# Weighted pass: the column numbers loaded in two halves instead of one group

**Profile.** One profiled execution on the slowest core, in us unless ns is written; L12 is line 12 of the kernel. 1 busy time (PEld: TensorE's weight loads), 2 busy tenths in 40 slices (PEclk: granted clock), 3 DMA queues, 4 the chain that ended last, 5 costly groups with the idle time before them and its releaser, 6 DMA issues. The chain is left out here.

```text
span 4314.9 us, 68089 instructions
## 1 busy us (share of the span) xinstructions
PE 2838.0 (66%) x12218; PEld 2144.1 (50%) x12219; DVE 1800.0 (42%) x4757; ACT 433.3 (10%) x704; POOL 2733.7 (63%) x2866
## 2 busy tenths in 40 slices
PE   7556585556755568666777777665566756664697
PEld 3444444444444444444556666544444456554574
DVE  4222252222522225344453333322222666667874
ACT  2000020000200002000021111110000111111334
POOL 3777757777677776777737777257775277774000
PEclk9777797777977779778779999877768888887799
DMA  6222222222222222222212222022222145453340
GB/s 170 55 55 56 56 85 55 55 55 56 89 55 55 56 55 88 55 55 55 55 47 54 54 54 53 20 53 55 55 55 45 63 154 157 153 156 107 108 146 15
DMA packets 167912, 315.13 MB, mean 73 GB/s; under 512 B 63863, under 2 KB 89662, under 8 KB 167138
## 3 DMA queue, kind: packets, MB, share of 16 engines
q0 software_dynamic: 94528, 207.40, 20.0%
q1 hardware_dynamic: 62882, 102.69, 7.5%
q10 hardware_dynamic: 10240, 2.64, 0.6%
HBM read 250.84 MB, written 61.65 MB: 72 GB/s over the span
## 5 line engine op out<-in xcount | busy, mean ns | idle before, releaser
L664 POOL DMA_INDIRECT ring<-m_tab,idx x1536 | 1461.3, 951 | 546.4 <-issue 465.0
L1609 PE MATMUL ps<-oh,ring 128*128 128x256 f32 (+1 forms) x2912 | 893.6, 469 | 502.5 <-DMA ring<-m_tab,idx 390.6
L1609 PE MATMUL ps<-nodes,ring 128*128 128x256 f32 (+1 forms) x2766 | 837.9, 465 | 446.0 <-DMA ring<-m_tab,idx 337.1
L1609 PEld LDWEIGHTS ps<-oh,ring 128*128 128x128 f32 x2912 | 646.7, 245 | 643.9 <-issue 543.5
L1609 PEld LDWEIGHTS ps<-nodes,ring 128*128 128x128 f32 x2766 | 606.9, 242 | 582.6 <-issue 486.7
L664 POOL DMA_INDIRECT ring<-x_tab,idx x768 | 727.8, 948 | 246.1 <-issue 228.0
L1123 DVE TENSOR_SCALAR oh<-iota,dl 128x256 f32<-128x256 f32 x1248 | 380.9, 376 | 968.5 <-PE ps L1609 962.2
L1123 DVE TENSOR_SCALAR nodes<-iota,dl 128x256 f32<-128x256 f32 x1183 | 365.8, 380 | 778.1 <-PE ps L1609 756.0
L664 POOL DMA_INDIRECT ring<-kv_tab,idx x416 | 403.6, 970 | 151.4 <-issue 126.4
L682 POOL TENSOR_TENSOR small<-small,bc 128x4 f32<-128x4 f32 (+1 forms) x28 | 31.0, 1108 | 476.3 <-DVE small L1220 476.3
L1609 PE MATMUL ps<-wpad,rts 128*128 128x128 f32 x832 | 158.5, 368 | 178.5 <-DVE pw L1386 178.5
(11 more groups left out here) (256 smaller groups left out, 2540.4 us busy)
## 6 DMA issues: line engine op xcount, KB each, us to landing
ring<-m_tab SPq DMA_DIRECT2D x4096, 0.5 KB
ring<-m_tab ACTq DMA_DIRECT2D x4096, 0.5 KB
ring<-x_tab SPq DMA_DIRECT2D x2048, 0.5 KB
ve_dr<-pw SPq DMA_DIRECT2D x52, 512.0 KB, 3.0
ring<-ve_dr SPq DMA_DIRECT2D x52, 512.0 KB, 3.5
ring<-m_tab,idx POOLq DMA_INDIRECT x1548, 3.5
m_tab<-ring SPq DMA_DIRECT2D x75, 256.0 KB, 2.2
ring<-x_tab ACTq DMA_DIRECT2D x1024, 0.5 KB
```

The costliest lines, as they stand in the source:

```text
L664: pool.indirect_dma_start(rows[:, j, :], None, table, bass.IndirectOffsetOnAxis(ap=idx[:, wave * WV + j:wave * WV + j + 1], axis=0)).then_ ...
L1609: return T.matmul(o, lhsT, rhs, start=start, stop=stop, skip_group_check=True)
```

**Old kernel.**

| what | us |
|---|---|
| median of three runs | 4316.69 |
| profiled execution, its time | 4316.81 |
| profiled execution, its span | 4314.9 |
| TensorE matmuls busy, whole span | 2838.0 (66%) |
| weighted pass, TensorE matmuls busy in 4046 to 4130 us | 75.07 of 84.00 |
| the same in 4130 to 4208 us | 69.90 of 78.00 |
| VectorE busy in 4046 to 4130 us | 71.29 of 84.00 |

**Computes.**

```python
ex = jnp.exp(alpha - amax[dst])                             # 50000 x 8
denom = jax.ops.segment_sum(ex, dst, num_segments=n)        # the denominators
alpha = ex / (denom[dst] + 1e-16)
msg = (v[src] + e) * alpha[:, :, None]
out = jax.ops.segment_sum(msg.reshape(-1, H * C), dst, num_segments=n)   # the values' sums
```

**Modification.** One call that loads 16 column numbers becomes two calls that load 8 each. The second half of the wave's 16 numbers (denominators) is loaded where all 16 were; the first half (values) is loaded between the denominators' products and the wait for the weighted values. Products, operands, order and waits are the same.

```diff
-def load_both(pe, row, wave):
+def load_part(pe, row, wave, part):
 
     return pe.bass.values_load_multi_w_load_instructions(
-        row[0:1, ds(wave * (2 * WV), 2 * WV)], engines=[mybir.EngineType.PE], min_val=0, max_val=NP + (WIN - 1) * 24,
+        row[0:1, ds(wave * (2 * WV) + part * WV, WV)], engines=[mybir.EngineType.PE], min_val=0, max_val=NP + (WIN - 1) * 24,
         skip_runtime_bounds_check_because="window starts are multiples of 128 under 3200 by construction")[1]
 
             def weigh(t, par, last):
                 for u in range(RING):
-                    cs = load_both(pe, cols_b, t * RING + u)
+                    cd = load_part(pe, cols_b, t * RING + u, 1)
                     if u == 0:
                         pe.wait_ge(b_e2, t + 1)
                     pe.wait_ge(b_ohb, t * RING + (u + 1))
                     for j in range(WV):
-                        mm(psf[:, ds(cs[WV + j], 24)], ohb[:, u, j, :], ex3f[:, par, u * WV + j, :], start=False,
+                        mm(psf[:, ds(cd[j], 24)], ohb[:, u, j, :], ex3f[:, par, u * WV + j, :], start=False,
                            stop=False)
+                    cv = load_part(pe, cols_b, t * RING + u, 0)
                     pe.wait_ge(b_ready, t * RING + (u + 1))
                     for j in range(WV):
-                        ins = mm(psf[:, ds(cs[j], P)], ring[:, u, j // 2, (j % 2) * D:(j % 2 + 1) * D],
+                        ins = mm(psf[:, ds(cv[j], P)], ring[:, u, j // 2, (j % 2) * D:(j % 2 + 1) * D],
                                  b_hot[u][:, j, :], start=False, stop=False)
                     ins.then_inc(b_used, 1)
```

**Forecast.** The prediction took TensorE's sequencer (loads and issues) to bound the weighted pass: 52 x 0.27 = 14 us for a second group's start, 4316.7 + 14 = 4331 us. It forecast 4330 us, 8 times in 10 between 4311 and 4350 us.

**After the run.** The edit hardly moved the run time (+0.3%).

The changed kernel takes 4326.95 us (median of 11 runs, 4320.46 to 4331.99) against 4314.34 us for the kernel before on the same chip (11 runs, 4309.01 to 4320.76). The ratio is 1.003, 95% interval 1.0021 to 1.004: 12.6 us or 0.3% slower. The profiled execution has a span of 4325.4 us, 10.5 us over the span before.

The account below looks back on a forecast made before the run.

Parts of the forecast that it names:

- The forecast that the time would rise by about 14 us: Weighted pass: a second load group's start adds 0.27 us in each of 52 waves, all moving the end, to 4331 us.
- The reading that the denominators' products run as fast as they are issued: TensorE, steady loop: eight denominator products take 1.02 us, about 127 ns apart, against 0.35 us when queued up.
- The step that the values' long work lets the sequencer get ahead: Weighted pass: the values' 2.05 us give a lead, spent on the 16 loads, of which the last 0.3 us shows.
- The price of a second group: Weighted pass: address arithmetic plus first-load latency of the added group, taken as 0.27 us, the idle time seen before.
- The address arithmetic: Part of a group's start: 0.19 us, from the loop's gap of 0.46 us against 0.27 us with constant addresses.
- The new gap ahead of the values: Denominators start without a gap, as a short burst; a gap opens before the values, with only denominators' short work queued.
- The larger fixed latency of 0.6 us a group: Alternative cost of the second group's start in the weighted pass: 0.6 us a group would give 4348 us.
- The way to a faster kernel: Weighted pass, array limits: loads hide, 13.5 us of issue gaps close, 4303 us; faster by over 0.2% had chance 0.15.

**Why the prediction was right, and where its sizes were off.**

The main cause: in the weighted pass TensorE's sequencer is busy all the time, and the change gives it one more register load per wave. One load of 16 numbers took 1.105 us, two of 8 take 0.590 us each, and the second one needs its own address arithmetic. With both loads put ahead of the denominators, so that nothing stands between denominators and values, the kernel still took 4324.51 us against 4314.76; with four loads of four numbers it took 4349.07 us. The number of loads sets the cost, the place does not.

The trace's own records of the sequencer give the account of one wave in the loop, in us (from 4106.3 us before, from 4100.4 us after):

| | before | after |
|---|---|---|
| address arithmetic ahead of a load | 0.109 | 0.119 + 0.095 |
| load, up to the next instruction | 1.168 | 0.650 + 0.648 |
| address of the exponentials | 0.092 | 0.092 |
| 16 products with their address operations, about 0.115 each | 1.880 | 0.930 + 0.950 |
| sum | 3.249 | 3.484 |

Nothing in this account waits, and it fills the time from one wave's products to the next: 3.25 us before and 3.48 us after. The added 0.235 us are 0.105 us of arithmetic and 0.130 us of load. One more register operation at each turn of the loop, 0.097 us in eight waves, makes it 0.247 us.

- **The forecast that the time would rise by about 14 us, to 4330 us, with the sequencer as the limit.** Right in direction and mechanism: 4326.95 us, 12.6 us more than the 4314.34 us of the kernel before beside it.
- **The reading that the denominators' products run as fast as they are issued, 127 ns apart.** Right, but they start 0.115 us apart; the 127 ns were 1.02 us divided by eight, and the 1.02 us hold the length of the last product too. What takes the 0.115 us is the register operation for the product's address. When the values' products reused the denominators' addresses, the sequencer handed out a wave's 16 products in 1.00 us instead of 1.88. The last address operation and all products behind it took 0.169 us with nine products, against 0.115 us with one, so a product of the values alone costs about 7 ns. The Trainium skill (TensorE: Matmul & The Clock Gate, "Wait — 56ns, not 53.3ns?") gives about 62 ns of the sequencer for a matmul when hardware decode is off. The 7 ns are far below that, so this is not what limits here.
- **The step that the values' long work lets the sequencer get ahead, and that it spends the lead on the load.** Right. The load of 16 starts 0.97 us after the values' first product and ends 1.1 us later, while the array works through the queue. The Trainium skill (TensorE: Matmul & The Clock Gate, the table of its head) gives TensorE a queue of 64 instructions; the runs show that work is queued ahead, but not this number.
- **The price of a second group, put at the 0.27 us of idle time that was seen ahead of the denominators.** This is the term that was mis-sized. That idle time is the tail of a long load that outlasts the queued work, and says nothing of what a group costs to start. Measured, a group's own cost is 0.076 us of load start and about 0.06 us of hand-over, and in the loop 0.10 us of address arithmetic. A wave of the loop became 0.247 us longer, near the 0.27 by chance; a written-out wave 0.107 us, where 0.27 was charged too. 40 x 0.247 + 12 x 0.107 = 11.2 us against the 14 us forecast.
- **The address arithmetic, priced at 0.19 us from the difference between the gaps of loop and written-out waves.** Half right: the difference is 0.109 us for the load's address and 0.092 us for the exponentials' address, and a second load repeats the first alone.
- **The new gap ahead of the values.** Right: 0.67 to 0.72 us in most waves of the loop, and the denominators start without a gap except at the loop's turn. That they would run as a short burst was wrong: they still take 0.92 to 1.02 us there, since the shorter load ends only half a microsecond or so before the values do, and then the array is back to waiting for each issue. Only behind values slowed by the clock do they run in a burst, of 0.35 to 0.41 us.
- **The larger fixed latency of 0.6 us a group, priced at 4348 us.** Ruled out: a whole load of four numbers takes 0.333 us. The Trainium skill (DMA: Bandwidth & Descriptors, "Latency and other measured facts") gives a floor of about 600 ns for `tensor_load`, the name that these loads bear in the trace; the 0.333 us measured here are below it, and the measurement decides.
- **The way to a faster kernel, 4303 us if the array were the limit.** It did not happen. When eight of the sixteen numbers were left unloaded and the values' products reused the denominators' addresses, with TensorE's products unchanged in number and size, the pass became 25.5 us shorter, twice the 13.5 us of idle time that an array-bound pass could give back. VectorE was then the limit, busy in 95.67 of 100 us. And in the changed kernel a wave whose values took 3.68 us instead of 2.05, at a granted clock of 0.52, left its loop iteration at 28.65 us, as long as the next one at full clock with 28.66.

About 5 us of the gain when the eight numbers were left out (31 us in all, 25.5 in the pass) lie before the pass in that profile, where nothing was edited, and stay unexplained beside a scatter of 4310.07 to 4322.81 us for the kernel before.

**What to carry to other kernels.**

Where an engine's gaps are put down to "issue", add up its sequencer's instructions over one round of the loop, register loads and register arithmetic included; if they fill the round, moving them moves the gap and not the end. Load many register values with one instruction: splitting costs per group, and each number costs 0.064 us besides. Look at the addresses too. Here they are the largest item, 1.88 us of a wave's 3.25, and two products that can share a computed address need it only once. The label on a gap can name a wait that had long been met; move the work in front of it and see whether the gap follows.

**What the runs showed of the hardware that was not expected.**

A load of registers from SBUF on TensorE's queue takes 0.333 us for 4 numbers, 0.590 us for 8 and 1.105 us for 16: it is nearly proportional to the count, with little fixed latency. For a product at a computed address the sequencer pays for the address: 0.115 us with a register operation, about 7 ns without one. A float32 product with 64 columns instead of 128 saved nothing at the lower clock (3.65 against 3.68 us for eight), where a weight load of 128 columns took 331 ns on average (granted clock 0.50, 4060 to 4200 us). And a pass that keeps TensorE busy without a gap can stay at the lower clock throughout: the granted clock was 0.50, the 1.2 GHz level, over 140 us with TensorE busy in all of them, while the kernel before, with its gaps, was granted 1.00 in the same stretch. No run here tells why.
